# Preparing the next batch in pieces of 512 columns over two slots

### What is the reference?

```python
# layer 1
down = jax.nn.relu(jnp.einsum('bld,bnd->bln', x, Wd_b) + bd)
up = jnp.einsum('bln,bdn->bld', down, Wu_b) + bu
x = x + up
# layer 2
mean = jnp.mean(x, axis=-1, keepdims=True)
var = jnp.mean(jnp.square(x - mean), axis=-1, keepdims=True)
out = (x - mean) * jax.lax.rsqrt(var + EPS) * weight + bias
x = (out + tar_bias) * weight + bias
# layer 3
a = gamma * (x * jax.lax.rsqrt(jnp.mean(x * x, axis=-1, keepdims=True) + EPS)) + beta
x = x + a_alpha * attention(a)              # 16 heads of 32
x = x + f_alpha * swiglu(ada_rmsnorm(x))    # hidden width 2048
```

### What does the change do?

The scaling by the inverse and the conditioning, which were one operation over 2048 columns and four over 512, become four `scalar_tensor_tensor` of 512 columns that read the broadcast inverse from PSUM; the bias goes to ScalarE (`shift`), which for the second norm also rounds to 16 bits (`a_hi`). `a_low` computes (scaled + bias) - rounded, chunk by chunk. `centre` becomes two halves of 1024 columns. In the slots these pieces run two chunks a slot, VectorE's in the slot of the TensorE step and the one after it, ScalarE's one slot later; only the last piece releases the bank. The second norm's steps move three slots earlier (41, 44 to 38, 41), its square and sum two.

```diff
--- before.py
+++ after.py
@@ -866,10 +866,9 @@
 KROWS = 3 * DH + 2 * HG
 PREP_STEPS = 10
 MEAN_STEP = 1 + C
-PREP_AT = [4, 7, 9, 11, 13, 18, 27, 30, 41, 44]
-SUM_AT = [14, 23, 37]
-SQUARE_AT = [21, 35]
-HIGH_AT = 50
+PREP_AT = [4, 7, 9, 11, 13, 18, 27, 30, 38, 41]
+SUM_AT = [14, 23, 35]
+SQUARE_AT = [21, 33]
 UNIT_MM = 24
 UNITS = 24
 FFN_MM = UNIT_MM * UNITS
@@ -1048,7 +1047,7 @@
         sq_done = sem("sq_done")
         inv_done = sem("inv_done")
         x3_part = sem("x3_part")
-        a_part = sem("a_part")
+        scaled_part = sem("scaled_part")
         a_hi_done = sem("a_hi_done")
         a_done = sem("a_done")
         x3_stored = sem("x3_stored")
@@ -1489,7 +1488,7 @@
 
                 def boundary(b, at, last):
                     if not last:
-                        pe.wait_ge(a_done, b + 2)
+                        pe.wait_ge(a_done, C * b + 2 * C)
                         project(b, "k", at, groups=(0, 1, 2))
                     turn(b, GROUPS - 1, last)
                     if not last:
@@ -1507,7 +1506,7 @@
                 pe.wait_ge(presets, 2)
                 for k in range(PREP_STEPS):
                     prep(None, 0, k)
-                pe.wait_ge(a_done, 1)
+                pe.wait_ge(a_done, C)
                 for i, name in enumerate("qkv"):
                     project(None, name, 2 * i)
                 pe.wait_ge(pattern_step, 1 + HG)
@@ -1539,9 +1538,18 @@
                     nc.scalar.activation(root_col[:], ps[:, 0:4], ACT.Sqrt, bias=t["eps5" if k == 0 else "eps6"][:])\
                         .then_inc(is_emptied(b, key), 1)
 
-                def a_high(n):
-                    act.wait_ge(a_part, C * n + C)
-                    nc.scalar.activation(a_hi[:], sq[:], ACT.Copy).then_inc(a_hi_done, 1)
+                def shift(b, n, k, c):
+
+                    if c < C - 1:
+                        act.wait_ge(scaled_part, 6 * n + 3 * k + c + 1)
+                    else:
+                        wait_emptied(act, b, ("prep", MEAN_STEP + 2 + 2 * k))
+                    if k == 0:
+                        nc.scalar.activation(xa[:, c, :], xa[:, c, :], ACT.Identity,
+                                             bias=t["tar"][:, c, bass.ds(n, 1)]).then_inc(x3_part, 1)
+                    else:
+                        nc.scalar.activation(a_hi[:, c, :], sq[:, c, :], ACT.Identity,
+                                             bias=t["cn"][:, CN_AB, c, bass.ds(n, 1)]).then_inc(a_hi_done, 1)
 
                 def project_high(b, name, gg):
                     ps = wait_filled(act, b, (name, gg))
@@ -1634,9 +1642,12 @@
                 relu(None)
                 squares(None, 0, 0)
                 root(None, 0)
+                for c in range(C):
+                    shift(None, 0, 0, c)
                 squares(None, 0, 1)
                 root(None, 1)
-                a_high(0)
+                for c in range(C):
+                    shift(None, 0, 1, c)
                 for name in "qkv":
                     for gg in range(4):
                         project_high(None, name, gg)
@@ -1667,8 +1678,11 @@
                                 squares(b, b + 1, SQUARE_AT.index(slot))
                             if slot in (PREP_AT[MEAN_STEP + 1], PREP_AT[MEAN_STEP + 3]):
                                 root(b, (PREP_AT.index(slot) - MEAN_STEP) // 2)
-                            if slot == HIGH_AT:
-                                a_high(b + 1)
+                            for k in range(2):
+                                at = slot - PREP_AT[MEAN_STEP + 2 + 2 * k] - 1
+                                if at in (0, 1):
+                                    shift(b, b + 1, k, 2 * at)
+                                    shift(b, b + 1, k, 2 * at + 1)
                         for gp in range(GROUPS - 1):
                             if slot == turn_slot(gp) - 1:
                                 o_high(b, gp, last)
@@ -1726,41 +1740,41 @@
                                                    in1=xa[:, c, :], op0=ALU.add, op1=ALU.add)\
                         .then_inc(is_emptied(b, key), 1)
 
-                def centre(b):
+                def centre(b, half):
                     key = ("prep", MEAN_STEP)
                     ps = wait_filled(dve, b, key)
-                    wait_all_emptied(dve, b, [("prep", c) for c in (2, 3, 4)])
-                    nc.vector.scalar_tensor_tensor(out=xa[:], in0=ps.unsqueeze(1).broadcast_to((P, C, S)),
-                                                   scalar=-1.0, in1=xa[:], op0=ALU.mult, op1=ALU.add)\
-                        .then_inc(is_emptied(b, key), 1)
+                    two = slice(2 * half, 2 * half + 2)
+                    wait_all_emptied(dve, b, [("prep", c) for c in ((1, 2) if half == 0 else (3, 4))])
+                    op = nc.vector.scalar_tensor_tensor(out=xa[:, two, :],
+                                                        in0=ps.unsqueeze(1).broadcast_to((P, 2, S)), scalar=-1.0,
+                                                        in1=xa[:, two, :], op0=ALU.mult, op1=ALU.add)
+                    if half == 1:
+                        op.then_inc(is_emptied(b, key), 1)
 
                 def inverse(b, k):
                     wait_emptied(dve, b, ("prep", MEAN_STEP + 1 + 2 * k))
                     nc.vector.reciprocal(invert_col[:], root_col[:]).then_inc(inv_done, 1)
 
-                def scale_by_inverse(b, k):
+                def scale_by_inverse(b, n, k, c):
                     key = ("prep", MEAN_STEP + 2 + 2 * k)
                     ps = wait_filled(dve, b, key)
-                    dst = xa if k == 0 else sq
-                    nc.vector.tensor_tensor(dst[:], xa[:], ps.unsqueeze(1).broadcast_to((P, C, S)), ALU.mult)\
-                        .then_inc(is_emptied(b, key), 1)
-
-                def condition(b, n, k):
-                    wait_emptied(dve, b, ("prep", MEAN_STEP + 2 + 2 * k))
-                    dst = xa if k == 0 else sq
-                    for c in range(C):
-                        if k == 0:
-                            scale, bias = t["w2"][:, c:c + 1], t["tar"][:, c, bass.ds(n, 1)]
-                        else:
-                            scale, bias = t["cn"][:, CN_AG, c, bass.ds(n, 1)], t["cn"][:, CN_AB, c, bass.ds(n, 1)]
-                        nc.vector.tensor_scalar(dst[:, c, :], dst[:, c, :], scale, bias, ALU.mult, ALU.add)\
-                            .then_inc(x3_part if k == 0 else a_part, 1)
                     if k == 0:
+                        dst, scale = xa, t["w2"][:, c:c + 1]
+                    else:
                         dve.wait_ge(x3_part, C * n + C)
-
-                def a_low(n):
-                    dve.wait_ge(a_hi_done, n + 1)
-                    nc.vector.tensor_tensor(a_lo[:], sq[:], a_hi[:], ALU.subtract).then_inc(a_done, 1)
+                        dst, scale = sq, t["cn"][:, CN_AG, c, bass.ds(n, 1)]
+                    op = nc.vector.scalar_tensor_tensor(out=dst[:, c, :], in0=xa[:, c, :], scalar=scale, in1=ps,
+                                                        op0=ALU.mult, op1=ALU.mult)
+                    if c < C - 1:
+                        op.then_inc(scaled_part, 1)
+                    else:
+                        op.then_inc(is_emptied(b, key), 1)
+
+                def a_low(n, c):
+                    dve.wait_ge(a_hi_done, C * n + c + 1)
+                    nc.vector.scalar_tensor_tensor(out=a_lo[:, c, :], in0=sq[:, c, :],
+                                                   scalar=t["cn"][:, CN_AB, c, bass.ds(n, 1)], in1=a_hi[:, c, :],
+                                                   op0=ALU.add, op1=ALU.subtract).then_inc(a_done, 1)
 
                 def project_low(b, name, gg):
                     first = 0 if b is None else 12 * b + 12
@@ -1928,12 +1942,14 @@
                 adapter_weights(0)
                 for c in range(C):
                     adapter_out(None, c)
-                centre(None)
+                for half in range(2):
+                    centre(None, half)
                 for k in range(2):
                     inverse(None, k)
-                    scale_by_inverse(None, k)
-                    condition(None, 0, k)
-                a_low(0)
+                    for c in range(C):
+                        scale_by_inverse(None, 0, k, c)
+                for c in range(C):
+                    a_low(0, c)
                 for name in "qkv":
                     for gg in range(4):
                         project_low(None, name, gg)
@@ -1960,16 +1976,18 @@
                                 adapter_weights(b + 1)
                             if slot in PREP_AT[1:5]:
                                 adapter_out(b, PREP_AT.index(slot) - 1)
-                            if slot == PREP_AT[MEAN_STEP]:
-                                centre(b)
+                            if slot - PREP_AT[MEAN_STEP] in (0, 1):
+                                centre(b, slot - PREP_AT[MEAN_STEP])
```

(14 more changed lines are left out.)

### What does the profiler show before the change?

The page is one execution under the profiler, slowest core; times in us unless marked ns, Lnnn a source line. Parts: engine busy times, 40 slices in busy tenths (PEclk is TensorE's granted clock), DMA queues, the critical chain, the costliest instruction groups (busy, mean ns, idle before and its releaser), DMA issues. The chain is left out here.

```text
span 3099.9 us, 48046 instructions
## 1 busy us (share of the span) xinstructions
PE 2779.9 (90%) x17938; PEld 1350.9 (44%) x17938; DVE 1906.4 (61%) x2575; ACT 1334.1 (43%) x1802; POOL 667.5 (22%) x323
## 2 busy tenths in 40 slices
PE   7789999999994376799999999999999999999989
PEld 4334444444442123344444544544544444444434
DVE  4667768768766245477477466566556656757542
ACT  3233323323323217546537536526626725735621
POOL 0300000000000105315315305404504504403400
PEclk9889999999996676799999999999999999999999
DMA  4544344444446240241442342252262162152222
GB/s 171 169 152 161 123 147 161 145 140 161 129 127 198 75 115 15 53 131 69 116 136 70 102 141 69 84 158 69 76 170 72 67 175 77 62 153 79 77 87 89
DMA packets 181450, 354.30 MB, mean 114 GB/s; under 512 B 46576, under 2 KB 104048, under 8 KB 174960
## 3 DMA queue, kind: packets, MB, share of 16 engines
q1 hardware_dynamic: 181232, 351.41, 36.0%
HBM read 280.05 MB, written 54.53 MB: 108 GB/s over the span
## 5 line engine op out<-in xcount | busy, mean ns | idle before, releaser
L1306 POOL TENSOR_TENSOR split_p<-prob,split_p 128x1024 f16<-128x1024 f32 x256 | 548.1, 2144 | 648.3 <-ACT split_p L1575 647.9
L1405 PE MATMUL ps_f<-f_hi,wring 128*128 128x512 f16 x2048 | 667.7, 382 | 18.3 <-DVE f_lo L1867 15.1
L1783 DVE TENSOR_REDUCE q_max<-ps_s 128x1 f32<-128x512 f32 x512 | 349.3, 686 | 119.6 <-PE ps_s L1413 117.5
L1566 ACT ACTIVATE prob<-ps_t 128x512 f32<-128x512 f32 x512 | 299.2, 592 | 268.7 <-PE ps_t L1429 238.8
L432 PE MATMUL ps_u<-h_hi,up_hi 128*128 128x512 f16 x1024 | 392.9, 384 | 10.5 <-DVE h_lo L646 10.5
L1405 PE MATMUL ps_f<-f_lo,wring 128*128 128x512 f16 x1024 | 391.4, 382 | 5.3 <-issue 5.3
L433 PE MATMUL ps_u<-h_lo,up_hi 128*128 128x512 f16 x1024 | 392.6, 383 | 0.0
L434 PE MATMUL ps_u<-h_hi,up_lo 128*128 128x512 f16 x1024 | 392.1, 383 | 0.0
L1405 PEld LDWEIGHTS ps_f<-f_hi,wring 128*128 128x128 f16 x2048 | 200.5, 98 | 273.1 <-issue 31.2
L585 ACT ACTIVATE gelu<-ps_u 128x512 f32<-128x512 f32 x128 | 76.3, 596 | 563.2 <-PE ps_u L434 563.2
L1405 PE MATMUL ps_f<-g_hi,wring 128*128 128x512 f16 x1024 | 313.2, 380 | 0.0
(11 more groups left out here) (212 smaller groups left out, 4524.1 us busy)
## 6 DMA issues: line engine op xcount, KB each, us to landing
ring<-in_hyper SPq DMA_DIRECT2D x128, 512.0 KB, 4.1
wring<-split_gh SPq DMA_DIRECT2D x128, 512.0 KB, 3.3
wring<-split_attn SPq DMA_DIRECT2D x64, 512.0 KB, 4.3
wring<-split_out SPq DMA_DIRECT2D x64, 512.0 KB, 3.8
qs<-split_p SPq DMA_DIRECT2D x96, 128.0 KB, 4.5
ks<-split_p SPq DMA_DIRECT2D x96, 128.0 KB, 4.6
x_next<-in_x SPq DMA_DIRECT2D x8, 1024.0 KB, 6.8
ring<-in_up SPq DMA_DIRECT2D x16, 512.0 KB, 4.1
```

The lines of the kernel that those rows point to most:

```text
L1306: nc.gpsimd.tensor_tensor(p_lo[:, h % 2, two, :], prob[:, two, :], p_hi[:, h % 2, two, :], ALU.subtract).then_inc(p_lo_done, 1)
L1405: mm = nc.tensor.matmul(ps_f[:, bank, :], lo if term == 2 else hi, r_lo if term == 1 else r_hi, start=(q == 0), stop=(q == count - 1))
L1566: nc.scalar.activation(prob[:, kb, :], ps, ACT.Exp, scale=SCORE_SCALE)\
L1783: nc.vector.tensor_reduce(q_max[:, gp % 2, qb, r:r + 1], ps, AX.X, ALU.max)\
```

### What were the times without the change?

| what | value |
|---|---|
| median of 3 runs | 3096.55 us |
| the profiled execution | 3102.0 us, span 3099.9 us |
| TensorE busy in the whole span | 2779.9 us (90%) |
| VectorE, ScalarE, GpSimd busy | 1906.4 (61%), 1334.1 (43%), 667.5 us (22%) |
| stretch 1330 to 1560 us (230 us): TensorE, VectorE, ScalarE, GpSimd busy | 220.73, 144.25, 121.47, 79.86 us |
| first preparation, 1015 to 1080 us: TensorE busy | 20.72 us, granted clock 0.58 |
| pass 0 (no feed-forward), 1080 to 1290 us: TensorE busy | 144.73 us, granted clock 0.67 |

### What was predicted before the run?

TensorE was taken as the limit in passes with feed-forward work. Bank waits 20, low clock 10 and the start -4 gave +26 us; with a little taken off, the forecast was 3118 us, range 3099 to 3142.

### What happened to the run time?

New time over old: 1.0089, so slower.

The kernel after takes 3125.07 us (median of 4 runs, 3122.3 to 3126.96), the kernel before 3096.09 us in the same comparison: 29 us more, a ratio of 1.0089, 95% interval [1.0073, 1.0105]. The profiled execution after took 3122.3 us, its span is 3120.3 us.

What follows compares the result with a forecast made beforehand.

Steps and rivals of the forecast that it cites:

- Its mechanism: Between VectorE's pieces other work runs, so the shared ps_s bank is held longer and TensorE waits: 3.3 us a pass.
- its two largest terms: In the six feed-forward passes: 20 us of longer waits for ps_s banks, and 10 us of low TensorE clock.
- The bank waits: TensorE's waits for ps_s: +1.5 us at the mean, +2.1 at the first inverse, +0.5 at the second, each pass.
- the 0.8: At the first inverse, some 0.8 us less wait, as the row maximum no longer stands behind the four scalings.
- Its 20 us for these items: Longer bank waits less the row maximum's saving: 3.3 us a pass, 20 us in six feed-forward passes.
- The low clock: Two new TensorE waits over 2 us may each bring the low clock, 1.7 us each; half of that, 10 us.
- The start: The first preparation, where each link is exposed, loses about 4 us through shorter scaling and overlapped rounding.
- a little off: An unsized deduction from +26 us: VectorE has 3 us less work a pass and TensorE's other waits may shrink.
- The strongest way to a faster kernel: Last pieces precede TensorE's request; the 2.3 us wait and low clock vanish: 4 us a pass, 4 at start, 3068 us.

### Why was the prediction right?

The prediction was 3118 us, 3099 to 3142, slower with a chance of 0.74. The measured time is 3125 us, 29 us above the 3096 before, where it had 21.5. Its mechanism, a bank that is held longer while other VectorE work runs between the pieces, is what the runs show; the sizes of its two largest terms were off in opposite ways, so that their sum came out close is in part luck.

**The main cause.** TensorE runs in order, and the preparation shares two PSUM banks with the scores. The changed kernel releases a preparation bank only after the second slot's pieces, and VectorE's list has unrelated work between the first and the second: a row maximum (0.69 us), after the mean also a feed-forward event (0.68), at the first inverse the negative maxima (0.78) and a feed-forward event (0.75), at the second the normalising of a head. So a bank whose reading takes 2.8 us is held for 5.05 us at the first inverse, and TensorE, at its limit in these passes, stands for it. With the pieces put back in one slot, and nothing else changed, the kernel took 3084.0 us, 41 us less: by the traces its six passes with feed-forward are 39.6 us shorter (29.1 us less waiting for these banks, 18.7 less lost to the low clock, 6.1 more of other waits), and pass 0 is 5.9 us shorter. With them still split but the second pieces at the head of their slot, ahead of the unrelated work, it took 3089.1 us. So the work between the pieces is the cause, and not the cutting. ScalarE's added bias isn't it either: ScalarE was busy 773 us in the six passes both with the pieces spread and with them in one slot.

**The bank waits, step by step.** The prediction had the bank held for 4.0 us at the mean, 4.4 at the first inverse and 4.6 at the second (for the mean its own pieces, 2.3 + 0.69 + 0.7, add to only 3.7); in the last of the six passes it was held for 3.6, 5.05 and 4.1. So it added 1.5 us of wait at the mean, 2.1 at the first inverse and 0.5 at the second, and took off 0.8 for a row maximum that no longer waits. The trace has +1.3 (0.87 to 2.13), +2.75 (0.65 to 3.40) and +0.7 (2.3 to 3.0), and the 0.8 is gone as said. The first inverse was sized too small because the prediction left out the two operations of the negative maxima that fall in slot 31 between its pieces. In six passes the three waits rose by 28.1 us (23.0 to 51.1). The other waits fell by 4.4: those for row maxima by 4.9, as forecast, and those for the negative maxima by 8.8, which the prediction didn't see though they were 10.2 us before; against these stand longer waits for the attention outputs and the queries. Its 20 us for these items came out as 23.2 (28.1 - 4.9).

**The low clock.** The prediction gave half of two new drops a pass, 10 us. Summed over windows of 10 us, TensorE lost 13.6 us to the low level (granted clock 0.50, 1.2 GHz) before and 18.7 us after, so +5.1 us: the right direction and half the size. The old kernel already had a drop after its 2.3 us wait in five of six passes, and in the changed one the same place had it in only three; the mean, with a wait of 2.1 us, had one in three of six and the first inverse, with 3.4 us, in five, where the old kernel had two (and one more behind a wait for the feed-forward). So there were 11 drops against 8. The length of one wait doesn't decide it: after the last 3.41 us wait, at 2619.9 us, the clock stayed at 1.00, and in the old kernel's third and fourth of these passes it fell some 2 us after waits of 0.65 and 1.47 us that stood 3 us apart. With all pieces in one slot the longest wait for a bank of `ps_s` was 1.7 us and one for the feed-forward 2.2 us, and the clock read 1.00 through all six passes. The Trainium skill, TensorE: Matmul & The Clock Gate, Part 1, says that the gate has two levels, and that activity releases the lower one. The traces agree: after the wait of 2.98 us that ended at 2649.0 us the granted clock is 0.50 from 2650 to 2652 us, with TensorE busy all the time, and 1.00 again from 2656 us.

**The start.** The prediction took 4 us off the first preparation, where nothing overlaps. From the input to the first projection it took 61.3 us before and 57.5 after: -3.8. The scaling and conditioning of 4.2 us became 2.7 each time. At the first inverse most of that is lost again, as the last bias ends 0.7 us behind; at the second the rounding and the low part now overlap the scaling, and from its start to the projection it took 5.4 us instead of 8.6.

**What it left out, and the sum.** It put nothing on pass 0, which became 2.5 us shorter, or on the last pass, which became 2.0 us longer. Sum by the two traces: -3.8 - 2.5 + 30.5 + 2.0 - 0.7 = +25.5 us; the timed medians differ by 29. In the six passes 28.1 (banks) + 5.1 (clock) - 4.4 (other waits) = 28.8 of the measured 30.5 us. The prediction had 30 there, 20 for the banks and 10 for the clock: the banks were 3 us too small and the clock 5 us too large, and the closeness of the two totals is luck. It took a little off since VectorE would have 3 us less work a pass. That step failed: VectorE's busy time fell by only 0.2 us a pass (149.3 to 149.1). About half of the missing part is the low part, which was one operation of 2.28 us and became four that take about 3.7.

**Where the other outcome lay.** The strongest way to a faster kernel was that the bank would be free before TensorE asked for it, 3068 us. That did not happen at any of the three places; but the fused operations in one slot came to 3084 us, 0.5% under the kernel before, with waits of 0.9, 1.1 and 1.7 us. By the traces it gained 3.9 us at the start, 8.4 in pass 0 and 9.1 in the six passes, and lost 2.0 behind them; in the six passes the bank waits are the same as before (22.0 against 23.0 us), and what is gone is the 13.6 us of low clock. So the change without the spreading is a gain, and the spreading a loss of more. How the fused operations would do at the old slots, 41 and 44, no run shows.

**What the runs add on the move of slots.** In the old kernel, moving the second norm to slots 38 and 41 alone gave 3111.4 us, 12 us slower, though the wait for the inverse's bank shrank from 2.3 to 0.6 us: four scalings over SBUF then took 3.81 us instead of 1.92 beside a GpSimd subtraction, and the row maximum behind them kept the scores waiting 3.4 us. Spreading these old operations as well gave 3112.7 us: 31.4 us more of bank waits against 29.5 less for the maxima, and 8.5 more lost to the low clock, which the remaining waits made up for in part. Spreading is an exchange. It costs 41 us in the changed kernel, where the four pieces block VectorE for only 2.8 us and there was little to give back: in one slot, TensorE's waits for the negative maxima were 1.4 us in six passes already, against 10.2 with the old operations.

### What carries over to other kernels?

Count how long a shared PSUM bank is held from the first read to the last release in the reader's program order, and not by the reader's own work: every operation that the list has in between is added to the hold. Cutting a long operation to let others through pays only where the block of the engine cost more than the bank did; price both before cutting, and put the last piece ahead of the next slot's other work. Where a matmul engine at its limit waits, look at the clock in the next windows too: here the kernel with the shorter waits lost 18.7 us less to the low clock, beside the waits themselves.

### What did the hardware show?

VectorE's conditioning over SBUF (`TENSOR_SCALAR`, 512 columns in fp32) takes 0.54 us; where a GpSimd subtraction of 2.13 us ran beside it, one of them took up to 2.45 us, and four took 3.81 instead of 1.92. In the changed kernel the scaling that reads the inverse from PSUM and x from SBUF took 0.737 to 0.748 us in all 24 cases at the second inverse, though in each of the six passes a GpSimd subtraction ran beside two of them. In the last such pass:

```profile
2647.59 1.40 DVE L1766 SCALAR_TENSOR_TENSOR sq<-xa,cn,ps_s 128x512 f32<-128x512 f32 x2
2647.62 2.13 POOL L1305 TENSOR_TENSOR split_p<-prob,split_p 128x1024 f16<-128x1024 f32 x1 [3.02 <-ACT split_p L1583]
```

The operation that makes the low part reads two SBUF tensors, and it did show stalls: 0.74 us as a rule, 1.63 where a GpSimd subtraction had started 1.0 us before it, once in each pass. The Trainium skill, SBUF — State Buffer, Who interferes with whom, says that a VectorE operation in a two-port mode, which `tensor_scalar` can enter, or with two SBUF inputs contends with a GpSimd operation that reads SBUF, and that the one that issues second is blocked until the first has ended; outside those modes, one with at most one SBUF input isn't. The durations agree in all three forms, 2.45, 1.63 and 0.748 us at most; which of two issued first isn't always to be read, as the slow conditioning's record starts at 2637.90 us and the subtraction's at 2637.92.
